# Units of 384 tokens across batch borders in the feed-forward and projection stages, and another order in the attention cores

### Which function is being tuned?

```python
h  = concat(patches @ Wtok.T, txt)                 # phase_a: tokens and the first attention
h1 = h + attention_1head(layernorm(h))
x  = act_qdq(layernorm(h1))                        # act_qdq: one scale for the whole tensor, from max|x|
gate = act_qdq(x @ Wgate.T)                        # gate_stage
gated = act_qdq(gate * fixed_qdq_u16(sigmoid(gate)))   # up_stage
o  = act_qdq(gated * act_qdq(x @ Wup.T))           # up_stage, product_stage
h2 = h1 + o @ Wdown.T                              # phase_f1
q, k, v = split(layernorm(h2) @ Wqkv.T); q, k = rotary(q), rotary(k)   # phase_f1
ctx = causal attention, 16 heads: 6 plain, 4 hyperbolic, 6 cosine     # attention_core "g"
h3 = h2 + ctx @ Wproj.T + b                        # phase_g1
x3 = layernorm(h3); q, k, v = x3 @ Wq + bq, ...    # phase_g1
ctx2 = attention without a mask, 16 heads          # attention_core "e"
x4 = x3 + layernorm(ctx2 @ Wo + bo)                # phase_g3
out = h3 + layernorm(mixture_top2_of_8(x4))        # phase_g3
```

### Which lines change?

The gate, up, product and both projection stages take 23 units of 384 tokens, in 3 tiles of 128, over batch borders; the last unit is partly padding. Scratch tensors have one flat token axis of 8832 places, so the cores read their batches from inside it. The rotary factors are loaded for each unit, since a unit may begin anywhere in a batch. In the cores ScalarE does its two copies of the shifts at the head of a step and not at its end. The helpers `is_last`, `pieces` and `landed` move out of `phase_g3`.

```diff
-def setup_constants(nc, ctx, rot_dram):
+def setup_constants(nc, ctx):
...
+RU = 128
+TU = NT * RU
+def units_of(NB):
+    return -(-NB * T_BATCH // TU)
+def of_parity(NB, u):
+    return (NB - u + 1) // 2
+def is_last(n, NB):
+    return isinstance(n[0], int) and 2 * n[0] + n[1] == NB - 1
+def unit(dram, n):
+    return dram.rearrange("(b t p) d -> b p t d", t=NT, p=RU)[batch_of(n)]
+def pieces(tile, dram, n, u, NB, tokens):
+    if not is_last(n, NB):
+        yield tile[:, u], unit(dram[0:tokens // TU * TU], n)
+        return
+    first = (NB - 1) * TU
+    whole, rest = divmod(tokens - first, RU)
+    yield tile[:, u, 0:whole], dram[first:first + whole * RU].rearrange("(t p) d -> p t d", p=RU)
+    yield tile[0:rest, u, whole], dram[first + whole * RU:tokens]
+def landed(n, i, NB):
+    return 16 * (i + 2 if is_last(n, NB) else i + 1)
...
 def gate_stage / up_stage:
+    T = TU
 def product_stage:
-    N = FT * T
+    N = FT * TU
 def phase_f1 / phase_g1:
+    T, R = TU, RU
...
 # multiply_pairs
-                last = nc.tensor.matmul(ps[:, f, 0:T], w[:, k, f * 128:(f + 1) * 128], x[:, k, :],
+                last = nc.tensor.matmul(ps[:, f, 0:TU], w[:, k, f * 128:(f + 1) * 128], x[:, k, :],
...
 # phase_f1, sync
+            def load_turns(n, u):
+                sp.dma_start(turns[:, u].rearrange("p x t d -> p (x t d)"), rot_dram[batch_of(n)])\
+                    .then_inc(turns_loaded[u], 16)
...
-                        sp.dma_start(parts_dram[batch_of(n), a, :, d0 * H:d0 * H + ROWS[j]]
-                                     .rearrange("k r t -> r k t"), parts[0:ROWS[j], u, j]).then_inc(p_stored[u], 16)
+                        sp.dma_start(parts_dram[a, :, d0 * H:d0 * H + ROWS[j]]
+                                     .rearrange("k r (n t) -> n r k t", t=T)[batch_of(n)], parts[0:ROWS[j], u, j])\
+                            .then_inc(p_stored[u], 16)
...
-            pipeline(sp, NB, ((next_o, 1), (store_h, 1), (store_parts, -1), (next_h, 1), (store_v, 0)))
+            pipeline(sp, NB, ((next_o, 1), (store_h, 1), (store_parts, -1), (next_turns, -1), (next_h, 1),
+                              (store_v, 0)))
...
 # phase_f1, vector: rotate
-                    cos = c["cos"][:, t].unsqueeze(1).unsqueeze(3).to_broadcast([R, 2, HD, H])
+                    cos = turns[:, u, 0, t].unsqueeze(1).unsqueeze(3).to_broadcast([R, 2, HD, H])
...
 # attention_core, sync
-                    stored = parts_dram[n, x].rearrange("k (d h) t -> (k d) h t", h=H)
+                    stored = parts_dram[x, :, :, 0:NB * T].rearrange("k (d h) (n t) -> n (k d) h t", h=H, t=T)[n]
...
             def load_v(n, u):
-                sp.dma_start(vp[0:R, u].rearrange("p t h w -> p (t h w)"), v_dram[n]).then_inc(v_loaded[u], 16)
+                sp.dma_start(vp[0:R, u].rearrange("p t h w -> p t (h w)"),
+                             v_dram[0:NB * T].rearrange("(n t p) w -> n p t w", t=NT, p=R)[n]).then_inc(v_loaded[u], 16)
...
 # attention_core, scalar
             def step(when, p, n, u, i):
+                for x, lo, hi in shifts_at(when, p, 1):
+                    act.wait_ge(S["turn"].sem, S["turn"].at(n, x + 1))
+                    act.wait_ge(laid[u], 16 * PARTS * (NSH * i + x))
+                    nc.scalar.copy(shift[0:hi - lo, u, 0], ps[0:hi - lo, 7, 0:T]).then_inc(S["hi"].sem, 1)
+                for x, lo, hi in shifts_at(when, p, 2):
+                    act.wait_ge(S["rest"].sem, S["rest"].at(n, x + 1))
+                    nc.scalar.copy(shift[0:hi - lo, u, 1], rest[0:hi - lo, u]).then_inc(S["mid"].sem, 1)
                 if when == "main":
...
-                for x, lo, hi in shifts_at(when, p, 1):
-                    ...
-                for x, lo, hi in shifts_at(when, p, 2):
-                    ...
...
 # program
-    x0 = scratch("x0", [NB, D, T])
-    xq = scratch("xq", [NB, 128, CT * T])
-    gate, up, gated, o = (scratch(n, [NB, 128, FT * T]) for n in ("gate", "up", "gated", "o"))
-    parts1 = scratch("parts1", [NB, 2, PARTS, HD * H, T], BF16)
-    extra1 = scratch("extra1", [NB, 2, SLOTS, NHYP, T], BF16)
-    parts2 = scratch("parts2", [NB, 2, PARTS, HD * H, T], BF16)
-    v1, v2 = (scratch(n, [NB, R, NT * H * VW]) for n in ("v1", "v2"))
+    tokens, NU = NB * T_BATCH, units_of(NB)
+    padded = NU * TU
+    h1, h2, h3, x3 = (scratch(n, [padded, D]) for n in ("h1", "h2", "h3", "x3"))
+    x0 = scratch("x0", [D, padded])
+    xq = scratch("xq", [NU, 128, CT * TU])
+    gate, up, gated, o = (scratch(n, [NU, 128, FT * TU]) for n in ("gate", "up", "gated", "o"))
+    parts1 = scratch("parts1", [2, PARTS, HD * H, padded], BF16)
+    extra1 = scratch("extra1", [2, SLOTS, NHYP, padded], BF16)
+    parts2 = scratch("parts2", [2, PARTS, HD * H, padded], BF16)
+    v1, v2 = (scratch(n, [padded, H * VW]) for n in ("v1", "v2"))
```

More of the change, by code:

```diff
@@ L85, in _ @@
                                     fill=NEG, base=0, pattern=[[1, R]], channel_multiplier=-1)
[L87 to L91, removed]
     return c
@@ L148, in sem @@
             return nc.alloc_semaphore("a_" + name)
+        h1_dram = h1_dram[0:NB * T].rearrange("(b t) d -> b t d", t=T)
+        x0_dram = x0_dram[:, 0:NB * T].rearrange("(c p) (b t) -> b p c t", p=128, t=T)
         wtok = sb("wtok", [128, KP, D])
@@ L634, in load @@
             def load(n, u):
-                sp.dma_start(x[:, u], x0_dram[batch_of(n)].rearrange("(c p) t -> p c t", p=128))\
-                    .then_inc(x_loaded[u], 16)
+                if is_last(n, NB):
+                    first = (NB - 1) * T
+                    to, of = x[:, u, :, 0:tokens - first], x0_dram[:, first:tokens].rearrange("(c p) t -> p c t", p=128)
+                else:
+                    to = x[:, u]
+                    of = x0_dram.rearrange("(c p) (b t) -> b p c t", p=128, t=T)[batch_of(n)]
+                sp.dma_start(to, of).then_inc(x_loaded[u], 16)
             def store_xq(n, u, i):
@@ L659, in _ @@
             for u in range(2):
-                sp.wait_ge(xq_stored[u], 16 * (NB // 2))
-                sp.wait_ge(stored[u], 16 * (NB // 2))
+                sp.wait_ge(xq_stored[u], 16 * of_parity(NB, u))
+                sp.wait_ge(stored[u], 16 * of_parity(NB, u))
         @block.scalar
@@ L774, in _ @@
             for u in range(2):
-                sp.wait_ge(up_stored[u], 16 * (NB // 2))
-                sp.wait_ge(gated_stored[u], 16 * (NB // 2))
+                sp.wait_ge(up_stored[u], 16 * of_parity(NB, u))
+                sp.wait_ge(gated_stored[u], 16 * of_parity(NB, u))
         @block.scalar
@@ L1011, in phase_f1 @@
         xT = sb("xT", [128, 2, CT, T])
+        turns = sb("turns", [R, 2, 2, NT, HD])
         rc = sb("rc", [R, 2, 2, HD, H])
@@ L1025, in phase_f1 @@
         o_loaded = [sem(f"o_loaded{u}") for u in range(2)]
+        turns_loaded = [sem(f"turns_loaded{u}") for u in range(2)]
         h_loaded = [sem(f"h_loaded{u}") for u in range(2)]
@@ L1033, in phase_f1 @@
         block = ctx.enter_context(nc.Block())
-        def tokens(dram, n):
-            return dram[batch_of(n)].rearrange("(t p) d -> p t d", p=R)
         @block.sync
@@ L1043, in load_h @@
             def load_h(n, u):
-                sp.dma_start(h[:, u], tokens(h1_dram, n)).then_inc(h_loaded[u], 16)
+                for to, of in pieces(h, h1_dram, n, u, NB, tokens):
+                    sp.dma_start(to, of).then_inc(h_loaded[u], 16)
+            def load_turns(n, u):
+                sp.dma_start(turns[:, u].rearrange("p x t d -> p (x t d)"), rot_dram[batch_of(n)])\
+                    .then_inc(turns_loaded[u], 16)
             def next_o(n, u, i):
@@ L1067, in store_v, with next_turns @@
                 sp.sem_inc(passed, 1)
-                sp.dma_start(v_dram[batch_of(n)], vp[:, u].rearrange("p t h w -> p (t h w)")).then_inc(v_stored[u], 16)
+                sp.dma_start(unit(v_dram, n), vp[:, u].rearrange("p t h w -> p t (h w)")).then_inc(v_stored[u], 16)
+            def next_turns(n, u, i):
+                if following(n, NB):
+                    sp.wait_ge(S["rot"].sem, S["rot"].at(n))
+                    sp.sem_inc(passed, 1)
+                    load_turns((n[0], n[1] + 2), u)
             def store_parts(n, u, i):
@@ L1087, in _ @@
                 load_h((0, u), u)
-            pipeline(sp, NB, ((next_o, 1), (store_h, 1), (store_parts, -1), (next_h, 1), (store_v, 0)))
+                load_turns((0, u), u)
+            pipeline(sp, NB, ((next_o, 1), (store_h, 1), (store_parts, -1), (next_turns, -1), (next_h, 1),
+                              (store_v, 0)))
             for u in range(2):
-                sp.wait_ge(h_stored[u], 16 * (NB // 2))
-                sp.wait_ge(p_stored[u], STORES * (NB // 2))
-                sp.wait_ge(v_stored[u], 16 * (NB // 2))
+                sp.wait_ge(h_stored[u], 16 * of_parity(NB, u))
+                sp.wait_ge(p_stored[u], STORES * of_parity(NB, u))
+                sp.wait_ge(v_stored[u], 16 * of_parity(NB, u))
         @block.gpsimd
@@ L1205, in rotate @@
```

(67 more changed lines are left out.)

36 lines of the change are left out of this document (17 added, 19 removed).

### What does the profiler show before the change?

How to read it: one execution, slowest core, us unless ns; L and a number is a source line. 1 busy time by engine, 2 the same in 40 slices (tenths; PEclk the granted TensorE clock), 3 DMA queues, 4 the chain that set the end, 5 groups by cost and what they waited for, 6 DMA issues and landing times. The chain is left out here.

```text
span 5506.1 us, 99275 instructions
## 1 busy us (share of the span) xinstructions
PE 4410.9 (80%) x26575; PEld 2865.4 (52%) x26575; DVE 3717.9 (68%) x9205; ACT 2374.3 (43%) x5474; POOL 599.8 (11%) x928
## 2 busy tenths in 40 slices
PE   6999788506888857777777767776998999688898
PEld 5777666303555535555555545554555555344444
DVE  4555439766777867766666645556777777477776
ACT  1222237552333337677767732223666666100000
POOL 0111000000000010000000011111111111122221
PEclk8999999857999977777777778888999999899999
DMA  2222369994444432222222235554333333211110
GB/s 80 76 73 76 125 232 385 372 418 146 129 123 129 131 81 69 69 75 71 66 69 75 69 86 155 155 156 105 93 92 92 92 89 75 68 52 46 49 46 26
DMA packets 389665, 635.48 MB, mean 115 GB/s; under 512 B 44598, under 2 KB 311412, under 8 KB 389492
## 3 DMA queue, kind: packets, MB, share of 16 engines
q1 hardware_dynamic: 377172, 632.25, 37.9%
q0 software_dynamic: 12320, 1.40, 0.2%
HBM read 353.96 MB, written 278.15 MB: 115 GB/s over the span
## 5 line engine op out<-in xcount | busy, mean ns | idle before, releaser
L1729 DVE TENSOR_REDUCE e_neg<-ps 91x1 f32<-91x273 f32 x1536 | 571.9, 427 | 136.2 <-PE ps L1550 128.8
L1662 ACT ACTIVATE e_probT<-ps 91x273 f32<-91x273 f32 x1536 | 491.5, 392 | 290.2 <-PE ps L1550 289.6
L2404 PE MATMUL ps<-m_we,m_xT 128*128 128x512 f32 x1104 | 524.2, 624 | 0.0
L1277 PE MATMUL ps<-k_downT,f_o 128*91 128x256 f32 x1152 | 260.1, 385 | 230.3 <-DVE f_o L1185 230.2
L1548 PE MATMUL ps<-c_mask_kq,c_identb 91*91 91x91 bf16 x1536 | 325.9, 243 | 110.7 <-ACT g_probT L1662 81.1
L1550 PE MATMUL ps<-e_k,e_q 96*91 96x273 bf16 x1536 | 343.5, 305 | 62.1 <-DMA e_k<-s_parts 27.3
L2338 DVE SCALAR_TENSOR_TENSOR m_acc<-ps,m_weight,m_acc 128x256 f32<-128x256 f32 x552 | 261.8, 481 | 178.9 <-PE ps L2404 168.4
L1550 PE MATMUL ps<-g_q,g_k 102*91 102x273 bf16 (+5 forms) x1536 | 329.4, 295 | 49.7 <-DVEq L1735 48.2
L1277 PEld LDWEIGHTS ps<-k_downT,f_o 128*91 128x91 f32 x1152 | 182.9, 161 | 299.1 <-issue 231.3
L2404 PEld LDWEIGHTS ps<-m_we,m_xT 128*128 128x128 f32 x1104 | 212.5, 199 | 224.7 <-issue 212.2
L1550 PE MATMUL ps<-e_q,e_k 128*91 128x273 bf16 x1536 | 285.6, 290 | 38.5 <-DMA e_q<-e_shift 36.6
(11 more groups left out here) (306 smaller groups left out, 9435.6 us busy)
## 6 DMA issues: line engine op xcount, KB each, us to landing
s_gate<-b_gate SPq DMA_DIRECT2D x32, 819.0 KB
c_g<-s_gate SPq DMA_DIRECT2D x32, 819.0 KB, 11.7
s_up<-c_up SPq DMA_DIRECT2D x32, 819.0 KB
s_gated<-c_gated SPq DMA_DIRECT2D x32, 819.0 KB
d_g<-s_gated SPq DMA_DIRECT2D x32, 819.0 KB, 10.0
d_u<-s_up SPq DMA_DIRECT2D x32, 819.0 KB, 10.3
s_o<-d_o SPq DMA_DIRECT2D x32, 819.0 KB
f_o<-s_o SPq DMA_DIRECT2D x32, 819.0 KB, 4.6
```

Of the source, the lines that this page charges most:

```text
L1277: last = nc.tensor.matmul(ps[0:R, t // 2, (t % 2) * D:(t % 2 + 1) * D], o[:, u, k, t * R:(t + 1) * R], downT[:, k, :], start=(k == 0), sto ...
L1662: nc.scalar.activation(probT[0:R, p % 8, b, :], src, ACT.Exp, scale=float(HD) ** 0.5 if kinds[h] == COS else 1.0)\
L1729: last = nc.vector.tensor_reduce(neg[:, u, t, h:h + 1], src, AX.X, ALU.max, negate=True)
L2404: last = nc.tensor.matmul(ps[0:R, EBANK[m % 4], :], xT[:, u, k, t * R:(t + 1) * R], we[:, k, 2 * p:2 * p + 2, :].rearrange("p e d -> p (e ...
```

### How long did it take before?

| What | Value |
|---|---|
| Median of 3 runs | 5524.6 us (5519.47 to 5539.08) |
| Profiled execution, time and span | 5507.82 us, span 5506.1 us |
| TensorE (PE) busy | 4410.9 us, 80% |
| TensorE weight load (PEld) busy | 2865.4 us, 52% |
| VectorE (DVE) busy | 3717.9 us, 68% |
| ScalarE (ACT) busy | 2374.3 us, 43% |
| GpSimd (POOL) busy | 599.8 us, 11% |
| DMA | 389665 packets, 635.48 MB, mean 115 GB/s |
| Mean granted TensorE clock | 0.867 |

### What did the forecast say?

Stages form a chain, each counting by itself: both projections paid by turn count with no engine full, the up stage bound by transfers. Savings 160 + 75 + 8 - 3 + 40 = 280 us give 5245 us, range 5165 to 5335.

### What happened to the run time?

The kernel now needs 5.3% less time.

The changed kernel takes 5234.39 us (median of 4 runs, 5225.99 to 5241.38) against 5530.7 us in the same series; the ratio is 0.9465, 95% interval 0.9443 to 0.9488. The profiled executions have spans of 5506.1 us before and 5225.9 us after, 280.2 us apart.

A forecast was written before the change was run, and what follows sets the result against it.

The forecast's parts named there:

- The down/QKV projection: First projection stage: no engine full, turns go from 32 to 23, each from about 22.3 to 24 us; saves 160 us.
- instructions on 91 partitions take as long on 128: Both projections: each turn is paid by count; only 273-column work grows, to 384 columns.
- The second projection: Query and key products keep their 123.2 us sum, the rest of TensorE's 404 us shrinks by up to 9/32; saves 75 us.
- from about 16 to 19 us: Second projection: forecast growth of one turn, with 23 turns in place of 32; saves 75 us.
- Gate, up and product stages: Gate may give 8 us; up, bound by transfers, and product together cost 3 us.
- time goes by bytes: Up stage: bound by transfers at DMA share 0.96, bytes grow 1%; with the product stage it costs 3 us.
- The cores: Both attention cores: ScalarE's earlier shift copies remove most of VectorE's 91.3 us wait in the first; 40 us gained in both.
- broken into pieces of 546 bytes: Both cores: loads fall into 546-byte pieces, for which a DMA share of 0.28 leaves room.
- late loads: Both cores, way to slower: over 4.5 us a batch in 64 batches eats the gain, near 5560 us; slower chance 0.02.

### Why was the prediction right in sum and wrong in three of its terms?

The main cause of the gain is the number of turns, 32 to 23, in stages whose turn hardly grew: 305 us came from the two projection stages, 160.2 and 144.7 us. Against it stands one real loss of 80 us, in a core whose instructions did not change. The forecast of 280 us met a difference of 280.2 us between the spans, and that is luck: the second projection gave 70 us more than forecast, the gate, up and product stages 17 us more and the cores 88 us less, and these cancel. Between the medians the difference is 296 us.

**The down/QKV projection: 160 us forecast, 160.2 measured.** The step was that instructions on 91 partitions take as long on 128, and that only 273-column work grows. It held: the normalisation of a tile took 395 ns on 91 partitions and on 128, VectorE's busy time went from 572.0 / 32 = 17.9 to 446.8 / 23 = 19.4 us a turn, the forecast being 1.6 us more, and a whole turn went from 21.8 to 23.2 us, where the forecast had 22.3 to 24. The forecast looked at VectorE, but TensorE was the busier one (632.9 us); its work went from 19.8 to 20.2 us a turn, so it did not change the sum. This rests on the two traces; no run took this stage apart.

**The second projection: 75 us forecast, 144.7 measured. This is the term that was mis-sized.** The forecast let a turn grow "from about 16 to 19 us". The wider query and key products add only 1.5 us (3.85 to 5.3). The 19 us come out if TensorE's work, the query and key products left out, shrinks by 9/32, 79 us, and the stage's idle time keeps its whole sum; but the idle time went with the turns, from 127 to 81 us in all. A turn measured 16.05 us before and 15.85 us after; 9 turns fewer at 16.05 us are 144 us. With the products cut back to 273 columns, as before, and 23 turns, the stage took 393.2 us against 535.6 us before the change, so fewer turns alone give the gain. The added 1.5 us cost nothing: the products stood in front of a wait of TensorE for VectorE's normalised tokens, which fell from 3.4 to 2.5 us a turn, and the rest was paid back by the clock: the granted clock of the stage rose from 0.82 to 0.90, and the value products behind the wait took 3.52 in place of 4.45 us a turn. In the run with 273 columns the turn was no shorter (15.80 us) and the clock fell to 0.83; that is one execution. In the kernel before, six matmuls that nothing needs, put into that wait, raised the clock to 0.95 and made the stage 42 us shorter (535.6 to 493.8 us), the kernel 0.66% faster (ratio 0.9934, 0.9908 to 0.9959). The Trainium skill, on the page TensorE: Matmul & The Clock Gate, section Part 1: The HAM clock gate, says that the throttled state is the default and that activity releases it; these runs agree.

**Gate, up and product stages: 5 us forecast, 21.7 measured.** The gate stage gave 10.2 us for 8. The up and product stages, put down as bound by transfers and 3 us longer, were 11.5 us shorter. The bytes of the up stage grew by 1%, as forecast, and the share of the DMA engines stayed at 0.96; the step that failed is that time goes by bytes. They moved 394 GB/s in place of 374, in 13252 packets in place of 18436. The stage took 239 to 252 us in three kernels with the old units and 229.8 to 230.6 us in five with the new ones, so the gain is real, 9 us or more; no run shows that the larger packets are its cause.

**The cores: 40 us gained forecast, 48 us lost measured.** The first core (core "g") was 31.8 us faster, of the same sign as forecast. With ScalarE's copies of the shifts put back at the end of the step it took 1206 us in place of 1184 and the kernel 18 us more; with whole loads in the second core the same edit cost 25 us (four runs of 5138 to 5155 us against four of 5171 to 5180 us). In five kernels with the new units the core took 1182 to 1184 us where the copies came early and 1206 to 1209 us where they came late, so some 20 us are due to the earlier copies. The other 10 us are not explained; the stage took 1195 to 1230 us in three kernels with the old units, in which it is the same. The copies took away 22 of 91 us of VectorE's wait for them, where the forecast said most of it.

The second core (core "e") was 80.1 us slower (943.0 to 1023.1 us). Here a step failed: that the loads, broken into pieces of 546 bytes, find room because the DMA engines are busy only 0.28 of the time. This cause is shown: with nothing changed but the size of the pieces in which it reads its queries and keys, 4368 bytes in place of 546 (they hold other tokens' values then), it took 946.4 us, and the kernel 5153.8 us (ratio 0.9304, 0.9271 to 0.9336) instead of 5234.4. With ScalarE's copies put back and the pieces left small it took 1026.4 us, with both edits 944.6 us. There was room for the bytes, as forecast, and the share rose only from 0.36 to 0.50. What suffered was the small transfer of the shifts, on which TensorE waits in each batch: it took 4.2 us in place of 2.5, and 2.6 us with whole pieces, and TensorE's longest wait for it went from 1.8 to 5.2 us and the sum from 36.6 to 98.1 us. The loads themselves landed later too (the keys after 5.1 us in place of 3.6), but TensorE waited for them no longer than before, 27.8 against 27.3 us in all. By the trace 33 of the 80 us are idle time of TensorE and 47 us its own work at a lower clock (0.96 to 0.88). This split is an account and not a cause: with the copies put back TensorE's work was 19 us shorter at a clock of 0.91, and the stage as long. What the lower clock costs by itself is open.

How the small transfer is held up inside the DMA engines no run shows. On the page DMA: Bandwidth & Descriptors, section Queues, rings and completion order, the Trainium skill says that an engine takes turns between its queues packet by packet. By the profile's packets this rule alone would not make the small transfer slower, since those that it meets became shorter, 63 ns in place of 159.

The forecast named late loads as its way to a slower kernel, "over 4.5 us a batch in 64 batches". It came true in one core, at 80.1 / 32 = 2.5 us a batch. In the first core, whose packets grew as much (36391 to 129366), nothing was lost that shows: with the copies put back TensorE waited 28.9 us for the small transfers against 25.0 us before, and the stage was no longer than before. It has one set of them a batch and the second core has three. Whether whole pieces would make the first core faster was not tried.

### What carries over to other kernels?

Where a stage is bound by a chain over engines and not by one of them, its time goes by the number of turns, and so does its idle time; added width costs only what lies on the chain, so ask of each widened instruction whether it stands in front of a wait. When a scratch tensor gets another layout, count the pieces that its reader will load, and look for the smallest transfer on the critical path that shares the DMA engines: the share of busy time does not show it. A wait of TensorE in every turn can be paid twice, in idle time and in a lower clock behind it. A sum that comes out right is no proof of its terms: compare stage by stage.

### What did the runs show of the hardware?

- Pieces of 546 bytes are dear at the same bytes. In core "e" the packets of the queue that loads and stores, at a mean of 660 bytes, took 63 ns each on one DMA engine, 10 GB/s, against 159 ns at 2.5 KB, 16 GB/s. The Trainium skill gives 512 bytes as the least transfer for line rate (DMA: Bandwidth & Descriptors, section Specifications); these pieces are above it, and the measurement decides.
- A DMA share of 0.50 does not keep a small transfer quick: three parts of 2 to 3 KB took 4.2 us beside loads in pieces of 546 bytes, and 2.6 us beside pieces of 4368 bytes at a share of 0.36.
- TensorE behind a wait of 3.3 us did six matmul calls of 256 columns in 5.19 us, and in 2.83 us where that wait was filled. Six other such calls in the wait, 2.75 us of work of no use to the result, saved 1.4 us a turn.
